# Raw activations transposed and projected first, layer norm folded into weights, values and denominators

## The edit

Chunk tiles of x are transposed without being normalised. The mean is taken out through the weights: TensorE multiplies `ident - averager` by `w_qkv` once, and VectorE copies the product out of PSUM into `w_rep` and `w3`. The factor 1/std is not put on queries and keys; the values and their column of ones are scaled by the key row's factors instead, and the row's own std times epsilon is added to the denominators (`eps_std`, `eps_spread`), by way of a small transpose and a trip through DRAM. The first keys are finished as a first tile of 128 columns and a rest of 384; queries' operand is projected first. Normalised x is still made on GpSimd for the residual, later. The warm-up goes from 12 matmuls to 7.

```diff
-WARM_UP = 12
+WARM_UP = 7
-FIRST_BOTH_LATE = ((1, 11, 13, 15), ...)
+FIRST_BOTH_LATE = ((4, 11, 13, 15), ...)
@@ gpsimd
+                nc.gpsimd.tensor_tensor(x1T[:, 0:P], ident[:, :], averager[:, :],
+                                        ALU.subtract).then_inc(centring_ready, 1)
-                    nc.gpsimd.memset(v_sb[:, :, heads, HD:HD + 1], 1.0).then_inc(v_pad, 1)
-                (copies of wqkv_sb into w_rep, two, and into w3, three)
-                normalise_x(1)
-                normalise_x(2)
-                pad_v(1)
-                normalise_x(3)
...
+                pool.wait_ge(q_lo_ready, 1)
+                pool.wait_ge(var_ready, NC)
+                for g in range(1, G):
+                    pad_v(g)
+                pool.wait_ge(rstd_ready, NC)
+                (eps_std = var_eps * rstd * DEN_EPS)
+                pool.wait_ge(angles_ready, 1)
+                for c in range(NC):
+                    normalise_x(c)
@@ scalar
                 def take_v(c):
                     act.wait_ge(v_done, c + 1)
-                    nc.scalar.copy(v_sb[:, chunk(c), :, 0:HD],
-                                   v_bank[c].rearrange("p (t h d) -> p t h d", t=TPC, h=H)).then_inc(v_ready, 1)
+                    act.wait_ge(var_ready, c + 1)
+                    nc.scalar.activation(v_sb[:, chunk(c), :, HD],
+                                         inv_var[:, chunk(c)].unsqueeze(2).to_broadcast([P, TPC, H]), ACT.Sqrt)
+                    for t in range(TPC):
+                        n = c * TPC + t
+                        last = nc.scalar.activation(v_sb[:, n, :, 0:HD],
+                                                    v_bank[c][:, t * P:(t + 1) * P].rearrange("p (h d) -> p h d", h=H),
+                                                    ACT.Copy, scale=inv_var[:, n:n + 1])
+                    last.then_inc(v_ready, 1)
...
-                root(0)
                 (copies of xT, two)
-                root(1)
-                take_head(k_head, sc[1][:, 0, :], 0, k_head_ready)
-                root(2)
-                take_head(q_head, pv[0][:, :], 1, q_head_ready)
+                take_xT(1)
+                take_head(q_head, pv[0][:, :], 0, q_head_ready, slice(0, CW))
+                take_head(k_head, sc[2][:, 1, :], 1, k_head_ready, slice(0, CW))
                 take_v(0)
-                take_xT(1)
@@ vector
                 statistics(0)
-                normalise_x(0)
+                take_weights()
                 statistics(1)
-                statistics(2)
-                low_rows_of(k_rep[:, 0, 0:CW], k_head, sc[1][:, 0, :], 1, k_head_ready)
-                low_rows_of(q_rep[:, 0, :], q_head, pv[0][:, :], 0, q_head_ready)
+                variance(0)
+                low_rows_of(q_rep[:, 0, :], q_head, pv[0][:, :], 0, q_head_ready, slice(0, CW))
+                low_rows_of(k_rep[:, 0, 0:CW], k_head, sc[2][:, 1, :], 1, k_head_ready, slice(0, P))
+                low_rows_of(k_rep[:, 0, 0:CW], k_head, sc[2][:, 1, :], 1, k_head_ready, slice(P, CW))
...
-                run_pass(0, [((0, 0), lambda: take_k(1)), ((0, 1), lambda: statistics(3)),
+                run_pass(0, [((0, 0), lambda: take_k(1)), ((0, 1), lambda: variance(1)),
+                             ((0, 2), lambda: statistics(2)), ((0, 4), lambda: variance(2)),
+                             ((0, 8), lambda: statistics(3)), ((0, 9), lambda: variance(3)),
@@ tensor
                 warm_up(WARM_UP, pv[0])
                 transpose_first()
+                pe.wait_ge(centring_ready, 1)
+                pe.wait_ge(wqkv_loaded, 16)
+                nc.tensor.matmul(sc[2][:, 1, 0:3 * D], x1T[:, 0:P], wqkv_sb[:, :], start=True,
+                                 stop=True).then_inc(w_centred, 1)
+                transpose_x(1)
                 pe.wait_ge(xT_ready, 2)
-                project_rep(1, sc[1][:, 0, :])
                 project_rep(0, pv[0][:, :])
-                pe.wait_ge(w3_ready, 3)
+                pe.wait_ge(w3_ready, 1)
+                project_rep(1, sc[2][:, 1, :])
+                pe.wait_ge(w3_ready, 1)
                 project_v(0)
-                transpose_x(1)
@@ score_step
+                    if first and g == 0 and k == 1:
+                        pe.wait_ge(rep_ready, 3)
...
-                        elif buf == 1:
-                            pe.wait_ge(rep_ready, 1)
-                        else:
+                        elif buf == 2:
+                            pe.wait_ge(rep_ready, 3)
                             pe.wait_ge(v_ready, 1)
```

More of the change, by code:

```diff
@@ L46 @@
 W_STEPS = 4
-WARM_UP = 12
+WARM_UP = 7
 PSUM_PAIRS = 3
 LAG = 2
-FIRST_BOTH_LATE = ((1, 11, 13, 15), (3, 8, 10, 12, 14), (3, 5, 8, 10), (5, 8, 11, 13))
+FIRST_BOTH_LATE = ((4, 11, 13, 15), (3, 8, 10, 12, 14), (3, 5, 8, 10), (5, 8, 11, 13))
 DVE_BOTH_LATE = ((), (), (12,), (3,))
@@ L144, in block_kernel @@
         rstd = sb("rstd", [P, NT])
+        var_eps = sb("var_eps", [P, NT])
+        eps_std = sb("eps_std", [P, NT])
+        eps_T = sb("eps_T", [NT, P])
+        eps_spread = sb("eps_spread", [P, NC, H * CW // P])
+        eps_dram = nc.dram_tensor("eps_dram", [NT, P], F32).ap()
         stats_p = sb("stats_p", [P, TPC, 6])
@@ L166, in block_kernel @@
         rows_own = sem("rows_own")
-        xn_tile = sem("xn_tile")
+        w_centred = sem("w_centred")
+        centring_ready = sem("centring_ready")
+        std_ready = sem("std_ready")
+        eps_std_ready = sem("eps_std_ready")
+        eps_saved = sem("eps_saved")
+        eps_T_ready = sem("eps_T_ready")
+        eps_loaded = sem("eps_loaded")
         rep_done = sem("rep_done")
@@ L179, in block_kernel @@
         ln_own = sem("ln_own")
+        stats_own = sem("stats_own")
         var_ready = sem("var_ready")
@@ L396, in _ @@
                     for g in range(G if c < NC - 1 else G - 1):
+                        if c == 0 and g == G - 1:
+                            sp.wait_ge(eps_T_ready, 1)
+                            sp.dma_start(eps_dram[:, :], eps_T[:, :]).then_inc(eps_saved, 16)
+                            sp.wait_ge(eps_saved, 16)
+                            for j in range(NC):
+                                sp.dma_start(eps_spread[:, j, :],
+                                             eps_dram[chunk(j), :].rearrange("t (u b) -> (t u) b", u=2)
+                                             .unsqueeze(0).to_broadcast([H, HD, H * CW // P])
+                                             ).then_inc(eps_loaded, 16)
                         if c < NC - 1:
@@ L414, in _ @@
                                         base=0, pattern=[[-1, P]], channel_multiplier=1).then_inc(ident_ready, 1)
+                pool.wait_ge(ident_ready, 1)
+                pool.wait_ge(averager_ready, 1)
+                nc.gpsimd.tensor_tensor(x1T[:, 0:P], ident[:, :], averager[:, :],
+                                        ALU.subtract).then_inc(centring_ready, 1)
                 def pad_v(g):
@@ L437, in normalise_x @@
                                             means(c), ALU.subtract).then_inc(centred, 1)
-                    pool.wait_ge(centred, c)
+                    pool.wait_ge(centred, c + 1)
                     nc.gpsimd.tensor_tensor(xn[:, chunk(c), :], xn[:, chunk(c), :],
@@ L441, in normalise_x @@
                                             ALU.mult).then_inc(xn_ready, 1)
-                normalise_x(1)
-                normalise_x(2)
-                pad_v(1)
-                normalise_x(3)
-                for g in range(2, G):
-                    pad_v(g)
-                nc.gpsimd.memset(averager[:, :], 1 / D).then_inc(averager_ready, 1)
+                pool.wait_ge(q_lo_ready, 1)
+                pool.wait_ge(var_ready, NC)
+                for g in range(1, G):
+                    pad_v(g)
+                pool.wait_ge(rstd_ready, NC)
+                nc.gpsimd.tensor_tensor(eps_std[:, :], var_eps[:, :], rstd[:, :], ALU.mult).then_inc(std_ready, 1)
+                pool.wait_ge(std_ready, 1)
+                nc.gpsimd.tensor_scalar(eps_std[:, :], eps_std[:, :], DEN_EPS, None,
+                                        ALU.mult).then_inc(eps_std_ready, 1)
+                pool.wait_ge(eps_std_ready, 1)
+                pool.wait_ge(angles_ready, 1)
+                for c in range(NC):
+                    normalise_x(c)
                 nc.gpsimd.memset(o_sb[:, :, 0:(G - 1) * HPG * HD], 0.0).then_inc(o_zero, 1)
-                pool.wait_ge(xn_ready, NC - 1)
-                pool.wait_ge(xn_tile, TPC)
+                pool.wait_ge(xn_ready, NC)
                 for c in range(NC):
@@ L456, in _ @@
                 pool.wait_ge(consts_loaded, 64)
-                pool.wait_ge(xT_done, NC + 1)
                 for c in range(NC):
@@ L550, in take_v, with take_head @@
                     act.wait_ge(v_done, c + 1)
-                    nc.scalar.copy(v_sb[:, chunk(c), :, 0:HD],
-                                   v_bank[c].rearrange("p (t h d) -> p t h d", t=TPC, h=H)).then_inc(v_ready, 1)
```

(72 more changed lines are left out.)

## The computation

```python
# x: (1, 2048, 128) f32; H = 16 heads, HD = 8
def layernorm(x):                      # no gamma, no beta
    return (x - mean(x)) / sqrt(var(x) + 1e-5)

def attn(x, w_qkv, w_out, b_out, gamma, beta):      # x is already layernorm(x0)
    q, k, v = split((x @ w_qkv).reshape(1, S, H, 3 * HD))
    s = relu(q @ k.T / sqrt(HD))                    # per head, 2048 x 2048
    o = (s / (sum(s) + 1e-6)) @ v
    y = x + o @ w_out + b_out
    return (y - mean(y)) * rsqrt(var(y) + 1e-5) * gamma + beta

x = x0 + attn(layernorm(x0), ...)
x = x + ffn(layernorm(x), ...)   # sqrt((x @ cos(theta + noise))**2 + (x @ sin(phi + noise))**2)
```

## The kernel as it stood

| what | before |
| --- | --- |
| median of 3 runs | 423.46 us (423.32 to 423.5) |
| the profiled execution: own time, span | 423.44 us, 421.6 us |
| TensorE (PE) busy | 412.7 us, 98% of the span |
| VectorE (DVE) busy | 331.6 us, 79% |
| ScalarE (ACT) busy | 338.6 us, 80% |
| GpSimd (POOL) busy | 48.3 us, 11% |
| PE busy in 35 to 110 us, and in each 100 us from there to 310 us | 75.00 us, 100.00 us |

### Its profile

How to read it: one execution, slowest core, us unless ns; L and a number is a source line. 1 busy time by engine, 2 the same in 40 slices (tenths; PEclk the granted TensorE clock), 3 DMA queues, 4 the chain that set the end, 5 groups by cost and what they waited for, 6 DMA issues and landing times.

```text
span 421.6 us, 8980 instructions
## 1 busy us (share of the span) xinstructions
PE 412.7 (98%) x3270; PEld 120.5 (29%) x3270; DVE 331.6 (79%) x652; ACT 338.6 (80%) x594; POOL 48.3 (11%) x62
## 2 busy tenths in 40 slices
PE   8899999999999999999999999999999999999995
PEld 6323222222222322222222322222222322222234
DVE  6776778788688897777778898777788798777856
ACT  2867888888788788888888888788888898888864
POOL 4794000000001000000400000000100100000111
PEclk9999999999999999999999999999999999999999
DMA  5127841001021100101011100101012000000200
GB/s 168 26 51 144 162 106 62 6 13 38 2 60 49 51 2 20 34 0 51 26 51 57 26 27 8 44 2 52 26 50 58 2 26 0 26 2 27 68 2 25
DMA packets 11133, 17.40 MB, mean 41 GB/s; under 512 B 3092, under 2 KB 4756, under 8 KB 10708
## 3 DMA queue, kind: packets, MB, share of 16 engines
q1 hardware_dynamic: 10948, 16.70, 14.7%
q10 hardware_dynamic: 144, 0.13, 0.2%
HBM read 3.86 MB, written 5.10 MB: 21 GB/s over the span
## 4 chain that ended last, share of the span: by engine, by line
PE 94%; DVE 2%; ACT 1%; DMA 1%; POOL 0%; issue 0%; DVEq 0%
PE pv L1101 60%; PE sc L1066 27%; PE pv L1156 2%; PE pv L998 1%; PE pv L1007 1%; PE pv L1019 1%; DMA x_sb<-x_dram 1%; PE pv L1127 1%; PE pv L1108 0%; DVE stats L697 0%; PE sc L1156 0%; PE pv L987 0%; DVE x L923 0%; PE sc L1108 0%; DVE xn L709 0%
## 5 line engine op out<-in xcount | busy, mean ns | idle before, releaser
L1101 PE MATMUL pv<-w_buf,v_sb 128*32 128x512 f32 x2048 | 272.3, 604 | 0.0
L743 DVE TENSOR_SCALAR w_buf<-sc 128x512 f32<-128x512 f32 x256 | 177.0, 691 | 71.5 <-PE sc L1066 62.1
L576 ACT ACTIVATE w_buf<-sc 128x512 f32<-128x512 f32 x256 | 153.3, 599 | 65.4 <-PE sc L1066 64.7
L582 ACT ACTIVATE w_buf<-sc 128x512 f32<-128x512 f32 (+1 forms) x254 | 182.5, 719 | 0.0
L1066 PE MATMUL sc<-q_rep,k_rep 32*128 32x512 f32 x1024 | 133.1, 494 | 0.6 <-ACT w_buf L582 0.6
L748 DVE TENSOR_SCALAR w_buf<-sc 128x512 f32<-128x512 f32 x182 | 125.0, 687 | 0.0
L1066 PEld LDWEIGHTS sc<-q_rep,k_rep 32*128 32x128 f32 x1024 | 51.7, 181 | 214.6 <-ACT w_buf L576 176.5
L1101 PEld LDWEIGHTS pv<-w_buf,v_sb 128*32 128x32 f32 x2048 | 40.4, 108 | 66.6 <-ACT w_buf L582 35.4
L473 POOL TENSOR_TENSOR oT<-o_raw,o_scale 128x512 f32<-128x512 f32 (+1 forms) x4 | 5.1, 1281 | 159.7 <-DMA o_scale<-inverse_dram 99.3
L489 POOL TENSOR_TENSOR mag<-sq 128x256 f32<-128x256 f32 x6 | 4.4, 728 | 77.5 <-ACT sq L622 77.5
L479 POOL TENSOR_TENSOR x<-x,mv 128x512 f32<-128x512 f32 (+1 forms) x5 | 4.4, 871 | 68.4 <-DVE x L840 55.6
(11 more groups left out here) (124 smaller groups left out, 148.1 us busy)
## 6 DMA issues: line engine op xcount, KB each, us to landing
pv_dram<-pv_sb SPq DMA_DIRECT2D x15, 256.0 KB, 2.0
q_rep<-q_hi SPq DMA_DIRECT2D x30, 64.0 KB, 2.1
q_rep<-q_lo SPq DMA_DIRECT2D x30, 64.0 KB, 2.1
k_rep<-k_hi SPq DMA_DIRECT2D x6, 256.0 KB, 4.2
k_rep<-k_lo SPq DMA_DIRECT2D x6, 256.0 KB, 5.4
x_sb<-x_dram SPq DMA_DIRECT2D x3, 256.0 KB, 3.9
o_raw<-pv_dram SPq DMA_DIRECT2D x3, 256.0 KB
o_scale<-inverse_dram SPq DMA_DIRECT2D x3, 256.0 KB
```

The source lines that it names most:

```text
L576: nc.scalar.activation(w_buf[:, s % W_STEPS, 0, :], early[:, 0, :], ACT.Relu).then_inc(relu[0], 2 if none else 1)
L582: nc.scalar.activation(w_buf[:, s % W_STEPS, 2:2 + n, :], late[:, 0:n, :], ACT.Relu).then_inc(relu[0], 1)
L743: nc.vector.tensor_scalar(w_buf[:, s % W_STEPS, 1, :], early[:, 1, :], 0.0, None, ALU.max).then_inc(relu[1], 2 if both else 1)
L1101: last = nc.tensor.matmul(bank[32 * i:32 * i + 32, :], v_sb[:, k, HPG * g + i, :], w_buf[:, s % W_STEPS, i, :], start=(k == 0), stop=(k == ...
```

## On the chip

About level: a run takes 0.46% less time than it did.

The changed kernel takes 421.43 us, median of 6 runs (421.09 to 422.16), beside 423.49 us (423.32 to 423.66) for the kernel before: a ratio of 0.9954, 95% interval 0.9945 to 0.9964. It is faster by 2.06 us. Its runs lie 1.07 us apart, those of before 0.34. The profiled execution took 422.16 us (span 420.4 us), the slowest of the six, so beside the profiled execution before (423.44 us) it shows only 1.28 us of the gain.

A forecast was written before the change was run, and what follows sets the result against it. The prediction took TensorE's nearly unbroken stream from the first score step as the bound; a start 1.6 us earlier less 0.4 us given back made 1.2 us, so 422.2 us, range 421.1 to 423.6.

The forecast's parts named there:

- What bounds the time: From the first score step at 12.12 us TensorE is nearly always busy, 21.78 of the next 22.88 us, so only an earlier start pays.
- The start: Front up to the first score step: scores start at about 10.5 us, 1.6 us earlier than 12.12.
- The terms up to 6.9 us: Front before the first projection: warm-up ends near 4.7 us, four transposes 0.9, centring product 0.85, VectorE's copy 0.3.
- VectorE's copy: Copy between the centring product and the first projection, forecast at 0.3 us.
- the centring product: TensorE's 384-column product in the front that takes the mean out through the weights, forecast at 0.85 us.
- the three products behind it: TensorE's projections of queries 1.12, keys 1.12 and values 1.05 us, with some 0.3 us lost between them.
- What the step waits for: The first score step, at about 10.5 us, starts behind the values, not behind the first tile of `k_rep`.
- What is given back: ScalarE's scaled values take 1.2 us, its first relu starts about 11.7; TensorE's 1.10 us idle up to 35 us grows about 0.4.
- The size of the gain: Whole kernel: 1.6 us earlier start less 0.4 us given back makes 1.2 us, so 422.2 us.
- The strongest way to slower: Five fewer warm-up matmuls leave TensorE's front at low clock: 2.9 us more, ending at 425.2 us.

## Review

### Why the prediction was right, and which steps of it missed

The measured outcome, 421.43 against 423.49 us, has one main cause: before, TensorE's first useful work, the transposes at 6.81 us, waited for loaded, reduced, normalised x and then had gaps of 0.46 and 0.43 us; now it starts as soon as the seven warm-up matmuls end, at 4.67 us, and TensorE runs without a gap to the end of the values' projection. The first score step came at 10.62 instead of 12.12 us in the profiles. The raw transposes and the short warm-up gain only together. With raw transposes and twelve warm-up matmuls the kernel took 423.37 us, no gain (ratio 1.0003); with seven in the kernel before it took 425.39 us, 2.0 us worse; with both it is 2.06 us better. And with both, but the transposes made to wait for the variance, the gain was gone (423.69 us).

- *What bounds the time.* The prediction said that TensorE is never idle for long behind the first score step, so only an earlier start pays. Right: behind the projection of chunk 0's queries the two profiles differ by 0.03 us in 393.
- *The start.* It put the first score step at 10.5 us, 1.6 us earlier than 12.12. The profile has 10.62. The sum was near by luck: its terms were not, and their errors cancelled (the first projection 0.94 us too early, what follows it 0.82 us too long). The terms up to 6.9 us also add up to 6.75 only (4.7 + 0.9 + 0.85 + 0.3). The work up to the first projection was forecast to end at 6.9 and ended at 7.84 us: the transposes of chunk 1, 0.84 us, were left out, though TensorE now does them ahead of the first projection and VectorE's copy, priced at 0.3, passes beside them; and the centring product was priced at 0.85 us, from a 512-column projection that had taken 1.12, and took 1.28 on the chain. Against that the three products behind it, priced at 1.12, 1.12 and 1.05 us plus 0.3 us of loss, follow each other at 0.86, 0.86 and 0.91 us: the start of one overlaps the end of the other.
- *What the step waits for.* It said that the score step comes behind the projection of the values and does not wait for the first tile of the finished keys, `k_rep`. In the profile it waits 0.17 us for `k_rep`. This is of no account: with the first keys finished in one piece instead of two the wait grew to 0.57 us, ScalarE's first relu did not move against its copies of the values, and the kernel took 421.61 us, which is not told apart from 421.43. The split of the keys is no measured part of the gain.
- *What is given back.* The forecast was 0.4 us of new idle time of TensorE, with ScalarE's scaled values at 1.2 us and its first relu at 11.7. The values take 10.49 to 11.77 us and the relu starts at 11.65, as said, but the stretch from the first score step to the projection of chunk 0's queries grew by 0.19 us only (16.76 to 16.95), and TensorE's idle time up to 35 us from 1.10 to 1.14. With plain copies in place of the scaled ones the kernel took 420.91 us, so by the medians the scaling costs about 0.5 us; the ranges of the two kernels overlap. The Trainium skill (ScalarE: Activation LUTs, What ACT_TABLE_LOAD costs) says that each per-partition pointer operand adds to an ACTIVATE's fixed time. The trace agrees in direction, 1.12 us for four scaled pieces of 128 columns and 0.59 for one plain copy of 512, but does not tell the operand from the number of pieces.
- *The size of the gain.* Forecast 1.2 us, measured 2.06. The mis-sized term is the start of the score steps in a typical execution. The sum agrees with the one execution profiled (1.28 us), but that is the slowest of six. In it the clock rose late, by the durations: the centring product took 1.49 us there and 0.81 in the profiles of the kernels with plain copies and with twelve warm-up matmuls, the chunk 1 transposes 1.04 against 0.60. With plain copies, which change nothing ahead of the values, the first score step came at 9.67 us, 0.95 us before 10.62. So the point at which the clock rises moves the front by about a microsecond. This fits the 1.07 us between the changed kernel's runs (0.34 before), but none of its faster runs was profiled, so for them it is argued. In the profile with the start at 9.67 us the chain had left TensorE and went through VectorE from 6.22 to 9.62 us, with the statistics of chunk 1 (0.78 us), to which the prediction gave no term; TensorE waited 0.17 us for it.
- *The strongest way to slower.* It said that with five warm-up matmuls fewer TensorE would do the front at its low clock, and the kernel would take 425.2 us. Taken alone, five fewer in the kernel before, the time came near that: 425.39 us, and in its profiled run (424.51 us) TensorE was granted 0.50 from about 9 to past 12 us, after idle times of 1.76 and 0.46 us. In the changed kernel it happened in part and only in some executions: about 1 us in the slowest run, by the durations above, and not the 2.9 us of the prediction, and no gap followed the warm-up. A wait for the variance put ahead of its transposes, 1.0 us of idle time, cost 2.26 us (423.69); with three more warm-up matmuls in that time it cost 1.29 us (422.72).

The Trainium skill (TensorE: Matmul & The Clock Gate, What's actually happening) says that the slow clock is the default and activity releases it, and that the point of change varies between runs of the same kernel. The traces agree: in the changed kernel, in the one with its first keys in one piece and in the one with plain copies TensorE has the same work up to the centring product, and this product took 1.49, 1.34 and 0.81 us.

What stays open: the unprofiled runs of the kernel before with seven matmuls that took 425.4 us and more have a mean granted clock of 0.999 or 1.0, so the low stretch of the profiled run is not theirs; that their clock rose later is argued, not shown. The same holds for the wait for the variance: its profiled run had a low stretch from about 15.3 to 18.7 us, but seven of its 12 runs have a mean clock of 1.0 and a median of 423.52 us. That idle time there costs more than its length is shown; through which stretch of low clock is not. Why 5 of 11 runs with twelve warm-up matmuls after the change, and none of the change's six, had a lower mean clock, was not tried. Nor was the move of ScalarE's double relu (the step in which it clips both halves of the scores, `FIRST_BOTH_LATE`) from step 1 to step 4, or queries ahead of keys.

### What to carry to other kernels

Taking a wait out of a front is worth nothing while something else, such as a warm-up, fills the same time; take both, and measure the two alone, since their effects need not add. Where TensorE leads the front, a gap in its first microseconds can cost more than its length (here 1.0 us unfilled cost 0.97 us more than filled): shorten the warm-up only by as much as useful work moves up. When the work of one engine in a front gets shorter, look at which engine comes next: in the profile with the fastest front here VectorE was on the chain from 6.22 to 9.62 us. Where runs of a kernel spread more than those of its forerunner, one profile is one draw; look where its time stands among the others before a gain is read from it.

### What was unexpected of the hardware

- Adding useless matmuls to idle time made a kernel faster by 0.97 us (423.69 to 422.72 us) without an earlier start of the transposes (5.95 against 5.89 us).
- The granted-clock column reads 1.00 from the start in every profile here, also over the warm-up, whose matmuls follow each other at 0.43 us; that this first stretch is at the low level is to be seen only in durations: the 14 records of the warm-up took 3.35 us, and eight records of the same shape in the values' projection 1.05; the 384-column product took 1.49 or 0.81 us. The stretches that show as 0.50 all come later: from about 9 to past 12 us in one kernel, from about 15.3 to 18.7 us in another.
- The clock fell at about 15.3 us and rose again at 18.7 in a kernel whose TensorE had been idle for 0.85 us just before, and not in the profile after, which has an idle 0.86 us at the same place in its work:

```profile
14.69 0.50 PE L1119 MATMUL sc<-q_rep,k_rep 32*128 32x512 f32 x2 [0.86 <-DVE w_buf L781]
```

The same idle time does not always cost the clock.
